# Two attention layers with an MLP on one core: a context load moved earlier in its block, the GELU stages respaced, and the stages ahead of block 0 reordered

**Trace summary.** The page is one execution under the profiler, slowest core; times in us unless marked ns, Lnnn a source line. Parts: engine busy times, 40 slices in busy tenths (PEclk is TensorE's granted clock), DMA queues, the critical chain, the costliest instruction groups (busy, mean ns, idle before and its releaser), DMA issues.

```text
span 1944.6 us, 83424 instructions
## 1 busy us (share of the span) xinstructions
PE 1808.8 (93%) x37468; PEld 1169.8 (60%) x37468; DVE 1409.1 (72%) x2389; ACT 1247.0 (64%) x2271; POOL 484.7 (25%) x498
## 2 busy tenths in 40 slices
PE   5889989999899999999899998999999999999986
PEld 4245647665566657666476665766566565766653
DVE  3677777777678786787777776777767777687752
ACT  2166756776576765777666775677657776576763
POOL 2041014103241042411423133410324104211130
PEclk8799999999999999999999999999999999999998
DMA  6434343351433534243431525325142343324100
GB/s 150 128 93 110 92 125 93 87 136 34 124 74 91 126 84 108 55 120 81 124 96 43 143 67 129 75 83 135 46 123 70 86 124 101 92 57 125 35 8 7
DMA packets 149786, 178.90 MB, mean 92 GB/s; under 512 B 35860, under 2 KB 113853, under 8 KB 149429
## 3 DMA queue, kind: packets, MB, share of 16 engines
q1 hardware_dynamic: 147285, 170.67, 33.6%
q10 hardware_dynamic: 2144, 2.90, 0.7%
HBM read 125.33 MB, written 48.16 MB: 89 GB/s over the span
## 4 chain that ended last, share of the span: by engine, by line
PE 69%; DVE 15%; DMA 5%; ACT 4%; POOL 3%; issue 2%; SPq 2%; ACTq 0%
PE p_misc L1116 23%; PE p_mx L1116 14%; PE p_sc L1116 14%; PE p_acc L1165 13%; DVE maxes L878 7%; DVE rest L958 3%; PE p_misc L1186 3%; ACT parts L734 2%; DMA scr_max<-max_rows 2%; DVE parts L969 1%; DVE o_den L906 1%; DMA ctxn<-in_ctx_dram 1%; ACT prob L788 1%; POOL parts L633 1%; POOL z L649 1%
## 5 line engine op out<-in xcount | busy, mean ns | idle before, releaser
L878 DVE TENSOR_REDUCE maxes<-p_mx 128x1 f32<-128x802 f32 x1024 | 980.2, 981 | 250.3 <-PE p_mx L1116 245.9
L788 ACT ACTIVATE prob<-p_sc 128x512 f32<-128x512 f32 (+1 forms) x1664 | 960.7, 598 | 230.4 <-PE p_sc L1116 208.6
L1116 PE MATMUL p_sc<-qst,kst 100*32 100x256 bf16 x13056 | 708.4, 274 | 23.5 <-ACT prob L788 16.7
L1116 PE MATMUL p_mx<-kst,qst 97*32 97x401 bf16 x8192 | 582.3, 341 | 34.4 <-DVE maxes L878 32.3
L1116 PEld LDWEIGHTS p_sc<-qst,kst 100*32 100x32 bf16 x13056 | 402.0, 97 | 291.2 <-ACT prob L788 86.9
L1165 PE MATMUL p_acc<-prob,vals 128*17 128x256 f32 x6656 | 543.0, 383 | 0.3 <-ACT prob L788 0.3
L1116 PEld LDWEIGHTS p_mx<-kst,qst 97*32 97x32 bf16 x8192 | 240.5, 96 | 75.6 <-DVE maxes L878 65.6
L633 POOL TENSOR_TENSOR parts<-rest,parts 128x512 bf16<-128x512 f32 (+1 forms) x144 | 140.4, 975 | 574.7 <-DVE parts L969 574.6
L1165 PEld LDWEIGHTS p_acc<-prob,vals 128*17 128x17 f32 x6656 | 196.9, 98 | 107.1 <-issue 63.7
L1116 PE MATMUL p_misc<-wv,ctxt 128*32 128x256 f32 x3136 | 199.5, 382 | 2.2 <-DVE rest L958 2.2
L1116 PE MATMUL p_misc<-ctxt,wk 128*32 128x512 f32 (+1 forms) x1952 | 190.5, 501 | 10.1 <-ACT z L766 8.2
(11 more groups left out here) (143 smaller groups left out, 1067.6 us busy)
## 6 DMA issues: line engine op xcount, KB each, us to landing
kst<-scr_k SPq DMA_DIRECT2D x384, 200.1 KB
scr_k<-parts SPq DMA_DIRECT2D x96, 384.0 KB, 3.2
ctxn<-in_ctx_dram SPq DMA_DIRECT2D x64, 384.0 KB
qst<-scr_q SPq DMA_DIRECT2D x384, 32.0 KB, 2.8
scr_q<-parts SPq DMA_DIRECT2D x16, 384.0 KB, 3.1
xin<-in_x_dram SPq DMA_DIRECT2D x8, 256.0 KB, 2.6
out_dram<-y SPq DMA_DIRECT2D x8, 256.0 KB, 2.0
scr_k<-parts SPq DMA_DIRECT2D x32, 48.8 KB, 2.4
```

The lines of the kernel that those rows point to most:

```text
L788: act.activation(prob[0:rows, u % 2, 2 * half:2 * half + 2, :].rearrange("p h t -> p (h t)"), p_sc[0:rows, half, :], ACT.Exp).then_inc(exp ...
L878: dve.tensor_reduce(maxes[:, c:c + 1], p_mx[:, c % 2, :, 0:CW], AX.XY, ALU.max).then_inc(chunk_done, 1)
L1116: ins = mm(into[r0:r1, :], weights[:, r0:r1], moving, start=start, stop=stop)
```

**Old kernel.**

- median of 3 runs: 1950.42 us (1949.88 to 3190.32)
- profiled execution: 1946.4 us, span 1944.6 us
- mean granted TensorE clock: 0.977 of full speed
- busy share: PE 93%, DVE 72%, ACT 64%, PEld 60%, POOL 25%
- instructions: 83424

**Computes.**

```
layer 0:  a = layernorm(ctx);  Q = x Wq^T, K = a Wk^T, V = a Wv^T
          x = x + tanh(gate) * (softmax(Q K^T / 4) V) Wo^T
layer 1:  h = layernorm(x);    Q = h q_w + q_b, K = ctx k_w + k_b, V = ctx v_w + v_b
          x = x + (softmax(Q K^T / 4) V) o_w + o_b
          x = x + gelu(layernorm(x) fc_w + fc_b) pj_w + pj_b      (1024 inner columns)
```

**Change tried.** Three edits. In the odd blocks (1, 3, ... 13) the context load begins at unit 15 and ends at unit 23. The FC pieces go from units 12, 17, 27, 32 to 12, 21, 27, 34 and the PJ pieces from 37, 41 to 41, 44, with tanh and the last product of each GELU chain one unit later behind their FC piece. Ahead of block 0 the V pieces leave the list: `first_value_tiles` makes all 13 tiles right behind Q in the four `p_mx` banks, with full-width matmuls; `second_setup` is cut into 14 steps, 6 ahead of the 16 chunks of MX and one behind each of chunks 1 to 8; K chunks 2 and 3 and Q get spaces of their own for the split; the value bias is stored behind Q and spread behind the second of the later K pieces; block 0's context load (for batch 1) goes from K to MX; and `fold_second` goes to unit 8 of block 0.

```diff
-POST1_AT = {5: ("WO", 0), 7: ("WO", 1), 10: ("HT",), 12: ("FC", 0), 17: ("FC", 1), 27: ("FC", 2), 32: ("FC", 3),
-            37: ("PJ", 0), 41: ("PJ", 1)}
+POST1_AT = {5: ("WO", 0), 7: ("WO", 1), 10: ("HT",), 12: ("FC", 0), 21: ("FC", 1), 27: ("FC", 2), 34: ("FC", 3),
+            41: ("PJ", 0), 44: ("PJ", 1)}
-CTX_LOAD_AT = (43, 23)
+CTX_LOAD_AT = (43, 15)
 FIRST = ([("XT",)] + [("T", k) for k in range(7)] + [("K", 0, c) for c in range(4)]
-         + [("Q",), ("V", 0), ("V", 1), ("V", 2), ("V", 3), ("V", 4), ("K", 1, 0), ("K", 1, 1), ("MX", NG), ("V", 5),
-            ("K", 1, 2), ("K", 1, 3), ("V", 6)])
-FIRST_CHUNKS = {("MX", NG): range(16), ("V", 5): range(16, 18), ("K", 1, 2): range(18, 20),
-                ("K", 1, 3): range(20, 21), ("V", 6): range(21, 16 + EARLY)}
+         + [("Q",), ("K", 1, 0), ("K", 1, 1), ("MX", NG), ("K", 1, 2), ("K", 1, 3)])
+FIRST_VALUES_AFTER = ("Q",)
+FIRST_CHUNKS = {("MX", NG): range(16), ("K", 1, 2): range(16, 19), ("K", 1, 3): range(19, 16 + EARLY)}
+SETUP_FIRST, SETUP_STEPS = 6, 14
...
-            back = units.index(u) - ((1, 2, 3, 4) if blk.attends else (0, 0, 1, 1))[after]
+            back = units.index(u) - ((1, 2, 4, 5) if blk.attends else (0, 0, 1, 1))[after]
...
+            if blk.n0 >= 0 or o not in (2, 3, 4):
+                buf = blk.split_buffer(o)
+                return parts[buf], rest[:, buf, :]
...
+                    elif o == 3:
+                        act.wait_ge(mask_stored, 16)
...
-                    if blk.n0 < 0 and piece == ("Q",):
+                    if blk.n0 == 0 and u == 8:
                         fold_second()
...
+                    for c in range(CH):
+                        ins = mm(p_mx[0:r, k // 2 % 2, k % 2, o:o + D], ctxt[:, j, c, 0:r], wv[blk.prep][:, c, :],
+                                 start=(c == 0), stop=(c == CH - 1))
...
+                        if blk.n0 < 0 and piece == ("MX", NG):
+                            for step in range(SETUP_FIRST):
+                                second_setup(step)
                         for g, c in cs:
                             chunk(blk, g, c)
+                            if g == NG and 1 <= c <= SETUP_STEPS - SETUP_FIRST:
+                                second_setup(SETUP_FIRST + c - 1)
```

More of the change, by code:

```diff
@@ L143, in split_ever @@
     def split_ever(self, o):
[L145 removed]
+        return self.n0 >= 0 or o >= 5
     def split_buffer(self, o):
@@ L384, in attended_batch, with split_space @@
             return {0: 0, 1: 1, 2: blk.i, 3: blk.i + 2, 14: 6, 15: 7}[blk.n0]
+        def split_space(blk, o):
+            if blk.n0 >= 0 or o not in (2, 3, 4):
+                buf = blk.split_buffer(o)
+                return parts[buf], rest[:, buf, :]
+            if o < 4:
+                own = (prob[:, 0, :, :] if o == 2 else g_t[:, 0:4, :]).rearrange("p h t -> p (h t)")
+                left = (prob[:, 1, :, :] if o == 2 else g_t[:, 4:8, :]).rearrange("p h t -> p (h t)")
+            else:
+                own = o_t[:, :, :].rearrange("p g t -> p (g t)")
+                left = x1[:, :, :].rearrange("p t d -> p (t d)")
+            return own[:, 0:768].bitcast(BF16).rearrange("p (k c) -> p k c", k=3), left[:, 0:512]
         def next_ctx(blk):
@@ L441, in _, with store_value_bias, spread_value_bias @@
             sp.dma_start(scr_mask, mask_h).then_inc(mask_stored, 16)
[L443 to L446, removed]
+            sp.wait_ge(mask_stored, 16)
+            def store_value_bias():
+                sp.wait_ge(bias_saved, 3)
+                with nc.allow_non_contiguous_dma(reason="a vector from columns, once"):
+                    sp.dma_start(scr_vb.rearrange("(c p) -> p c", p=P), cols[:, 39:41]).then_inc(vb_moved, 16)
+            def spread_value_bias():
                 sp.wait_ge(vb_moved, 16)
[L448 to L451, removed]
+                with nc.allow_non_contiguous_dma(reason="a bias spread over the heads' rows, once"):
+                    for q in range(HG):
+                        sp.dma_start(vb_pad[0][32 * q:32 * q + DH, :],
+                                     scr_vb.rearrange("(g q d) -> q d g", q=HG, d=DH)[q]).then_inc(vb_moved, 16)
             def place_bias_rows():
@@ L545, in visit @@
                     for k in range(CTX_PARTS + 1):
-                        if blk.n0 < 14 and (u == CTX_LOAD_AT[blk.par] + CTX_STEP * k if blk.attends else piece == ("K", 1, 1)):
+                        if blk.n0 < 14 and (u == CTX_LOAD_AT[blk.par] + CTX_STEP * k if blk.attends else kind == "MX"):
                             if k == 0:
@@ L562, in visit @@
                         fetch_queries(blk, 0)
+                        store_value_bias()
+                    if blk.n0 < 0 and piece == ("K", 1, 1):
+                        spread_value_bias()
                         fetch_keys(n + 1, blk, 1, blk.prep_b, True)
@@ L815, in visit @@
                         save_piece(blk, piece)
+                    if blk.n0 < 0 and piece == FIRST_VALUES_AFTER:
+                        for k in range(NT // 2 + 1):
+                            act.wait_ge(first_values, k + 1)
+                            js = tile_pair(k)
+                            rows = tile_rows(js[0])
+                            act.activation(vals[0][0:rows, js[0]:js[-1] + 1, :, 0:DH],
+                                           p_mx[0:rows, k // 2 % 2, k % 2, 0:D * len(js)].rearrange(
+                                               "p (j h d) -> p j h d", j=len(js), h=H),
+                                           ACT.Copy).then_inc(first_values_saved, 1)
                     if not blk.attends and piece:
@@ L957, in do_piece @@
                     if kind == "K":
-                        dve.scalar_tensor_tensor(out=rest[:, buf, 0:w], in0=res[:, 0:w], scalar=bias,
-                                                 in1=parts[buf][:, 0, 0:w], op0=ALU.add, op1=ALU.subtract
+                        dve.scalar_tensor_tensor(out=left[:, 0:w], in0=res[:, 0:w], scalar=bias,
+                                                 in1=ps[:, 0, 0:w], op0=ALU.add, op1=ALU.subtract
                                                  ).then_inc(misc_saved, 1)
```

98 lines of the change are left out of this document (64 added, 34 removed).

**After the run.** The kernel now needs 1.5% less time.

The changed kernel takes 1925.71 us (median of 4 runs, 1921.35 to 1929.22). The kernel before took 1954.36 in the runs that stand beside it, so the ratio is 0.9853, 95% interval 0.983 to 0.9877: 28.7 us less, against 33 forecast. One of those four runs, at 3190.32 us, was in a slower state; the 21 runs of the kernel before that stand beside the first experiments, all fast, have their median at 1954.51. The profiled execution took 1921.35 us, 25.05 less than that of before; its mean granted clock is 0.985.

The account below looks back on a forecast made before the run. PE, busy 93% of the span, was taken as the bound. Gains of 8.5, 20.4, 6.8 and 2.3 us, less 4.9, gave 33, with 0 ahead of block 0: 1917 us from the 1950.42 median, range 1902 to 1940.

Parts of the forecast that it names:

- the 4.9 held back: Units 15 to 23 of seven blocks: 0.7 us each set against the gains for waits that could not be placed.
- The load's wait goes in all seven blocks: Odd blocks: DVE's 28.1 us of waits for the context load end; on PE they cost 1.20 and 1.36 in block 3.
- the rival that the saves there would wait: Seven odd blocks: three key saves each wait for stores moving beside the loads, 42 us lost, 1959 us; chance 0.05.
- 1.42 at unit 15, six times: Blocks 3 to 13: a later tanh finds POOL done, ending PE's wait at unit 15; 8.5 us gained in all.
- The new wait at FC 2: Unit 27, blocks 3 to 13: ACT waits 1.40 us for POOL, and K at unit 28 passes it to PE.
- FC 3's 1.37 ends and nothing follows: Units 26 to 38: PE's 1.37 us wait at K 3 behind FC 3 ends with FC 3 two units later.
- Units 26 to 38 at 30.7, 39 to 51 at 32: Block 3's stretch lengths after the change: about 30.7 us (34.4 less the 3.7 of a moved PJ) and about 32.
- Half of the 1.11 ahead of the scores stays: Block 3, units 26 to 38: PE's 1.11 us gap only half goes, as the save behind also waits for a store.
- The GELU edit as a gain of its own, some 10 us of the 33: Case that the load stays late: only the GELU edit is left, some 10 us, giving 1940 us; chance 0.03.
- the sum of 0: Stages ahead of block 0 and what block 0 gives back: no net gain, between -6 and +9 us.
- more goes: Rival: FC 2 wait hidden, nothing lost at units 15 to 23, full clock ahead of block 0: 1899 us; chance 0.12.
- the next wait takes its place: Rival: POOL ends FC 1's product late, the K store ends the stretch, half the blocks' gain lost: 1933 us; chance 0.18.

Follow-up runs that it names:

- the first experiments: Follow-up runs, each timed against the kernel before in five rounds; listed first are the three edits one at a time: 1926.04, 1965.17 and 1956.35 us.
- the load alone: Kernel before with only the odd blocks' context load moved to begin at unit 15 in place of 23: 1926.04 us, 0.9857.
- GELU alone: Kernel before with only the new FC and PJ units and the later tanh and last product: 1965.17 us, 1.0056.

**Why the prediction was right, and where its steps were not.**

The time was 1925.7 against 1917, inside the range. Of the two causes that the forecast adds up in the blocks, one carried it: the load alone gives 0.9857. The GELU edit came to about 2 us, six losses of 0.6 against 5.6 won in block 15. That the total stayed in the range is in part luck. By part, from the profiles (us, each rounded by itself):

| part | forecast | measured |
|---|---|---|
| units 13 to 25 of blocks 3 to 13, less the 4.9 held back | 3.6 | 4.1 |
| units 26 to 51 of blocks 3 to 13 | 20.4 | 11.1 |
| block 1, units 26 to 38 | 6.8 | 5.6 |
| block 15 | 2.3 | 5.8 |
| up to unit 26 of block 1 | 0 | -1.3 |
| sum | 33 | 25.4 |

Point by point:

- **The load's wait goes in all seven blocks: shown**, by the row that is gone and by the load alone. The term was too small: 2.56 per odd block forecast, 3.2 measured. It was read from the two gaps of block 3, and in other blocks part of the wait's price was PE's time at a lower clock. Stores beside loads cost nothing that shows: with the load alone ACT's waits for key stores read 18.1 us in 5, about as before (16.4 in 5), and none of them lies at units 13 to 25 of an odd block, against the rival that the saves there would wait. That all transfers share the engines and interleave (the Trainium skill, DMA: Bandwidth & Descriptors, Issuing engines are not separate DMA queues) did not decide here. The 4.00 in block 1, which the prediction took for the price of loads beside stores and a fetch, was not that: it stayed at 3.80 with the load alone.
- **1.42 at unit 15, six times: the row is gone, and only 0.7 of it was won** (32.0 to 31.3), which the 4.9 set aside for such waits covers. FC 1 stood a unit behind K 1 and waited 0.39 us for DVE's read-out; it now stands a unit behind the K piece at unit 20, where a group's maxima end, and waits 0.82. MX behind it waits 0.31.
- **The new wait at FC 2: shown as forecast**, 1.22 against 1.40, on PE at the next K, with ACT waiting 2.59 for POOL in block 3. It is the wait that FC 3 had there before (2.77 on ACT, 1.37 on PE), at another piece.
- **FC 3's 1.37 ends and nothing follows: wrong.** This is the step that failed. The prediction read who is late for FC 3's chain, and not what stands ahead of FC 3 in `p_misc`. Behind K 3 it met DVE's maxima, 1.95 in the blocks, 11.7 us in six; moving it won 1.1 per block and passed 1.30 on to MX.
- **Units 26 to 38 at 30.7, 39 to 51 at 32**: 32.2 in five blocks (33.6 in block 3) and 32.0. The miss of 1.5 lies in the FC 3 row of 1.95.
- **Half of the 1.11 ahead of the scores stays: wrong, at no price.** It was a row of block 3 (0.52 to 0.71 in the others); the store's wait behind it ended with the load, and no such gap is left after the change. The sum had dropped it whole.
- **The GELU edit as a gain of its own, some 10 us of the 33: wrong.** By itself it loses 11 us (1.0056), behind the load it loses about 0.6 in each odd block and wins 5.6 in block 15, of which 2.3 were forecast. The prediction added the edits up; the gap of 1.20 had been the part of a wait of 3.8 that FC 3 and the stand behind it left uncovered, so what FC 3 is worth at unit 32 depends on whether the load is late.
- **Block 15: 5.8 against 2.3.** The prediction saw one wait of PE there, 2.27, which became 1.07. Another of 1.90 ahead of MX became 0.33, one of 1.18 ahead of PJ went, and FC 3, which took 3.20 us behind the 2.27, takes 1.90.
- **Block 1: 5.6 against 6.8.** Its third stretch fell to 27.8, where 26.6 was forecast. MX waits 1.37 for K 3's read-out there, behind the maxima once more (0.20 before).
- **Ahead of block 0: the sum of 0 held, by two errors that cancel.** The mask landed early, so the chunks started at 56.8 and not at 61; the wait for the value bias, 4.89, was not seen: the prediction took the spread out of the front and did not ask which set-up step reads it. Half clock for most of the chunks was right. Block 0 began at 97.4 (96 forecast). What block 0 gives back, 2.2 by the forecast, is not shown: profiles with the same order there differ by up to 3.3 us at block 1's unit 26.

The three-part rival "more goes" fails on the row at FC 2; "the next wait takes its place" is right in kind, at FC 3 instead of the K store, with half its price.

Not settled: how the value bias stored early holds the mask's store back, and why the clock fell in block 3 after the change and not in the five blocks that have the same waits.

**What to carry to other kernels.**

Where pieces share one buffer in order, look at what stands ahead of a moved piece as well as at what it feeds: a piece put behind one that is read out late inherits that wait. A gap on an engine can be the uncovered end of a longer wait, so price edits to the cover and to the wait together, and try each alone. Read a wait in every block that has it, and the clock of the stretch beside it, before pricing it. Set-up work that fills gaps is free only if the engine has gaps at the clock that it really gets.

**What the runs showed of the hardware.**

- A small store can land late, and so can the store issued just ahead of it. The value bias, stored at 55.13 in the changed kernel, kept SP waiting for 6.9 us ahead of the spread at 63.67. Issued 0.33 us behind the mask's store, it put the first key store, which waits for the mask, 13.2 us behind the mask's issue (26.44 to 39.59), and 13.1 in the run with FC 2 and FC 3 later as well. Without it, in the run with FC 3 alone later, SP waited for the mask until 34.12, 8.3 us behind its issue at 25.82; in the changed kernel it had landed by 34.67, when that store went out behind POOL's work.
- PE fully busy does not by itself get the higher clock. In the changed kernel the granted clock, third column from the end, read 0.50 (1.2 GHz) with PE busy for 2.00 of 2.00 us on shift steps and chunks, and 1.00 (2.4 GHz) in a later such stretch on bias rows and chunks:

```profile
58.00:60.00 2.00, 2.00 (x17) 1.08 (x13) 1.59 (x2) 0.00 (x0) 0.00 (x0) 0.50 1.49 14
...
76.00:78.00 2.00, 2.00 (x23) 0.87 (x22) 1.15 (x3) 0.00 (x0) 0.00 (x0) 1.00 0.02 5
```

The rule that steady work releases the gate (the Trainium skill, TensorE: Matmul & The Clock Gate, Part 1: The HAM clock gate) is borne out by the second row and not by the first.
- The clock that PE gets behind a wait is part of the wait's price. FC 3 took 1.90 us ahead of the wait for the load and 3.60 behind it (GELU alone), and 1.94 or 3.36 behind the same wait of 1.95 in blocks 5 and 3 of the changed kernel.
- Full-width value matmuls cost about what narrow ones do for the same columns, as the prediction took without a row: all 13 tiles took 11.49 us of PE, in one run of 52, 0.88 a tile; a narrow piece of two tiles takes 1.94 us, 0.97 a tile, both at a granted clock of 1.00.

```profile
36.66 11.49 PE L1176 MATMUL p_mx<-wv,ctxt 128*128 128x256 f32 x52
...
508.21 1.94 PE L1186 MATMUL p_misc<-wv,ctxt 128*32 128x256 f32 x32
```
